# Taking the second norm, the routing and the gates off VectorE in a causal top-32 attention and expert block

## The diff under test

For the first three chunks the second norm leaves VectorE. TensorE adds the residual inside the accumulation (a product with the identity), ScalarE copies the sum out and gathers its row sum (`lift`), GpSimd makes minus the mean, ScalarE squares and sums (`square`), GpSimd makes the inverse root and scales. In the routing, VectorE keeps the maximum (which now comes out negated) and the two instructions that find the top two with their places; GpSimd does the rest. The last residual of the first three chunks is one more product with the identity, and ScalarE copies the result out. The gates and the scaling of the first norm's later quarters go to GpSimd, the second modulation to ScalarE. The places of the pieces in `CHUNK_WORK` and `BESIDE` change with that. The fourth chunk keeps its norm and routing on VectorE.

```diff
-CHUNK_WORK = {(5, 2): (('project', 0),), (6, 0): (('root', 0),), (6, 3): (('norm', 0),), (7, 0): (('router', 0),), ...
-BESIDE = {1: ((4, 'inputs', 0),), 6: ((22, 'norm', 0),), 7: ((4, 'scale', 0), (19, 'logits', 0), (30, 'route', 0)), ...
+CHUNK_WORK = {(5, 2): (('project', 0),), (5, 3): (('lift', 0),), (6, 0): (('square', 0), ('root', 0)), (6, 2): (('norm', 0),),
+              (6, 3): (('router', 0),), (7, 0): (('pick', 0),),
...
+BESIDE = {6: ((26, 'logits', 0),), 7: ((4, 'route', 0),), 10: ((14, 'logits', 1), (26, 'route', 1)),
+          14: ((4, 'logits', 2), (12, 'route', 2))}
...
+            def minus_mean(c):                                     # GpSimd
+                pool.wait_ge(s["lifted"], c + 1)
+                pool.tensor_scalar(nmean2[:, :], sum2[:, :], -1.0 / D, 1.0, ALU.mult, ALU.mult).then_inc(s["ln2"], 1)
+            def scale_2(c):
+                pool.wait_ge(s["squared"], c + 1)
+                pool.tensor_scalar(var2[:, :], ssq2[:, :], 1.0 / D, EPS, ALU.mult, ALU.add).then_inc(s["ln2"], 1)
...
+                pool.tensor_tensor(rstd2[:, :], var2[:, :], minus_half[:, 0:1], ALU.pow).then_inc(s["ln2"], 1)
...
+                pool.tensor_scalar(xn2[:, :], x2[:, c, :], nmean2[:, :], rstd2[:, :], ALU.add, ALU.mult).then_inc(s["xn2_done"], 1)
...
+            def biased_scores(c):
...
+                pool.tensor_tensor(rinv[:, :], rtotal[:, :], minus_one[:, 0:1], ALU.pow).then_inc(s["pick"], 1)
...
+                pool.tensor_scalar(score[:, :], rexp[:, :], rinv[:, :], 1.0, ALU.mult, ALU.mult).then_inc(s["pick"], 1)
...
+                pool.tensor_tensor(rbias[:, :], score[:, :], col("gb"), ALU.add).then_inc(s["route"], 1)
...
+            def pick(c):                                           # cast, two hits, their sum, rw: GpSimd
...
+            def logits_max(c):                                     # VectorE
+                dve.wait_ge(s["log_full"], c + 1)
+                dve.tensor_reduce(rneg[:, :], MID[:, 0:E], AX_X, ALU.max, negate=True).then_inc(s["rneg_done"], 1)
+            def top_two(c):
+                dve.wait_ge(s["route"], c + 1)
+                dve.max(rtop[:, :], rbias[:, :]).then_inc(s["top"], 1)
...
+                dve.max_index(ridx[:, :], rtop[:, :], rbias[:, :]).then_inc(s["top"], 1)
...
-                if st == 2:
-                    gate_rows()                                    # four VectorE instructions; now five of GpSimd after step 1
...
+            def lift(c):                                           # ScalarE
+                act.wait_ge(s["y_full"], c + 1)
+                act.activation(x2[:, c, :], MID, ACT.Copy, accum_out=sum2[:, :]).then_inc(s["lifted"], 1)
+            def square(c):
+                act.wait_ge(s["ln2"], 3 * c + 1)
+                act.activation(xn2[:, :], x2[:, c, :], ACT.Square, bias=nmean2[:, :], accum_out=ssq2[:, :]).then_inc(s["squared"], 1)
+            def finish(c):
+                act.wait_ge(s["y2_full"], c + 1)
+                act.activation(osum[:, c, :], pY[:, 0:D], ACT.Copy).then_inc(s["fin_done"], 1)
...
+                if c < FINAL:                                      # TensorE, output projection
+                    pe.wait_ge(s["xres_ready"], NC_)
+                    pe.matmul(MID, ident[:, :], xres[:, c, :], start=True, stop=False)
+                pe.matmul(MID, OT[:, :], woT_ga[:, :], start=c == FINAL, stop=True).then_inc(s["y_full"], 1)
...
+                if c < FINAL:                                      # TensorE, end of the experts
+                    ins = pe.matmul(pY[:, 0:D], ident[:, :], x2[:, c, :], start=False, stop=True)
```

More of the change, by code:

```diff
@@ L174, in pieces @@
                 yield "slot", st
+        yield "finish", FINAL - 1
 def expert_slots():
@@ L278, in build_program @@
         meanvar2 = sb("meanvar2", [P, 2])
+        nmean1 = sb("nmean1", [P, NQ])
+        sum2 = sb("sum2", [P, 1])
+        nmean2 = sb("nmean2", [P, 1])
+        ssq2 = sb("ssq2", [P, 1])
+        var2 = sb("var2", [P, 1])
+        score = sb("score", [P, E])
         rstd2 = sb("rstd2", [P, 1])
@@ L317, in build_program @@
             wo_ready w2_ready xres_ready
-            stat1 rstd1 rstd2 ln1 xT_full hT_done k_full q_full v_full keys_zeroed k_evac q_evac v_evac qb_first qb_rest zeroed
+            stat1 rstd1 rstd2 nmean1 ln1 lifted squared ln2 rneg_done top pick xT_full hT_done k_full q_full v_full keys_zeroed k_evac q_evac v_evac qb_first qb_rest zeroed
             scores scopied search nmax e1_done e2_done p_done  pt_full pt_evac pv_done o_evac rsum_done rown_done
-            norm_done ot_done OT_evac y_full norm2 xn2_done ln2T_full h2T_done log_full route rexp_done rw_done
+            gate_rows norm_done ot_done OT_evac y_full norm2 xn2_done ln2T_full h2T_done log_full route rexp_done rw_done
             rwT_full rwT_done
@@ L424, in _ @@
             pool.tensor_copy(bv_wide[:, :], col("bv").to_broadcast([P, P])).then_inc(s["wide"], 1)
+            pool.wait_ge(s["c_silu"], 1)
+            pool.tensor_copy(c_wide[:, :], c_silu[:, :].to_broadcast([P, P])).then_inc(s["wide"], 1)
             pool.tensor_scalar(minus_ident[:, :], ident[:, :], -1.0, 0.0, ALU.mult, ALU.add).then_inc(s["consts"], 1)
@@ L430, in _, with gate_rows @@
             root_1(1, NQ)
+            pool.tensor_scalar(nmean1[:, 1:NQ], meanvar1[:, 1:NQ, 0], -1.0, 1.0, ALU.mult, ALU.mult).then_inc(s["nmean1"], 1)
+            pool.wait_ge(s["nmean1"], 1)
+            pool.wait_ge(s["rstd1"], 2)
+            for q in range(1, NQ):
+                pool.tensor_scalar(xn1[:, q, :], xin[:, q, :], nmean1[:, q:q + 1], rstd1[:, q:q + 1], ALU.add, ALU.mult)\
+                    .then_inc(s["ln1"], 1)
+            def gate_rows():
+                pool.wait_ge(s["rows_done"], 1)
+                pool.tensor_scalar(g_sign[:, :, :], rows[:, 0:2, :], 0.0, 2.0, ALU.is_ge, ALU.mult).then_inc(s["gate_rows"], 1)
+                pool.wait_ge(s["gate_rows"], 1)
+                pool.tensor_scalar(g_sign[:, :, :], g_sign[:, :, :], -1.0, 1.0, ALU.add, ALU.mult).then_inc(s["gate_rows"], 1)
+                pool.wait_ge(s["gate_rows"], 2)
+                pool.tensor_tensor(g_size[:, :, :], rows[:, 0:2, :], g_sign[:, :, :], ALU.mult).then_inc(s["gate_rows"], 1)
+                pool.wait_ge(s["gate_rows"], 3)
+                pool.tensor_scalar(g_size[:, :, :], g_size[:, :, :], 0.25, 1.0, ALU.max, ALU.mult).then_inc(s["gate_rows"], 1)
+                pool.wait_ge(s["gate_rows"], 4)
+                pool.tensor_tensor(gates[:, :, :], g_sign[:, :, :], g_size[:, :, :], ALU.mult).then_inc(s["gates_ready"], 1)
             def spread(lo, hi):
@@ L479, in normalise, with last_root @@
                 own_outputs(pool, st).then_inc(s["norm_done"], 1)
[L481 to L484, removed]
+            def last_root():
+                pool.wait_ge(s["norm2"], 4)
+                pool.tensor_tensor(rstd2[:, :], veps2[:, :], minus_half[:, 0:1], ALU.pow).then_inc(s["rstd2"], 1)
+            def minus_mean(c):
+                pool.wait_ge(s["lifted"], c + 1)
+                pool.tensor_scalar(nmean2[:, :], sum2[:, :], -1.0 / D, 1.0, ALU.mult, ALU.mult).then_inc(s["ln2"], 1)
@@ new lines, in _ @@
+            PICKS = 6
+            def biased_scores(c):
+                pool.wait_ge(s["rexp_done"], c + 1)
+                pool.tensor_tensor(rinv[:, :], rtotal[:, :], minus_one[:, 0:1], ALU.pow).then_inc(s["pick"], 1)
+                pool.wait_ge(s["pick"], PICKS * c + 1)
+                pool.tensor_scalar(score[:, :], rexp[:, :], rinv[:, :], 1.0, ALU.mult, ALU.mult).then_inc(s["pick"], 1)
+                pool.wait_ge(s["pick"], PICKS * c + 2)
+                pool.tensor_tensor(rbias[:, :], score[:, :], col("gb"), ALU.add).then_inc(s["route"], 1)
@@ new lines, in pick @@
+            def pick(c):
+                pool.wait_ge(s["top"], 2 * c + 2)
+                pool.tensor_copy(ridf[:, :], ridx[:, 0:2]).then_inc(s["pick"], 1)
+                pool.wait_ge(s["pick"], PICKS * c + 3)
+                pool.tensor_scalar(rhit[:, 0, :], col("iota"), ridf[:, 0:1], 1.0, ALU.is_equal, ALU.mult).then_inc(s["pick"], 1)
+                pool.tensor_scalar(rhit[:, 1, :], col("iota"), ridf[:, 1:2], 1.0, ALU.is_equal, ALU.mult).then_inc(s["pick"], 1)
+                pool.wait_ge(s["pick"], PICKS * c + 5)
+                pool.tensor_tensor(rhit[:, 0, :], rhit[:, 0, :], rhit[:, 1, :], ALU.add).then_inc(s["pick"], 1)
+                pool.wait_ge(s["pick"], PICKS * c + 6)
+                after(pool, s["rwT_full"], c)
+                pool.wait_ge(s["ones"], 5)
+                pool.wait_ge(s["padded"], 3)
+                pool.tensor_tensor(rw[:, 0:E], score[:, :], rhit[:, 0, :], ALU.mult).then_inc(s["rw_done"], 1)
@@ L530, in _ @@
                         next(slots)
+                    elif what == "lift":
+                        minus_mean(i)
                     elif what == "root":
-                        inverse_root(i)
+                        if i == FINAL:
```

(104 more changed lines are left out.)

20 lines of the change are left out of this document (10 added, 10 removed).

## The computation

```
h = layernorm(x) * (1 + ca) + sa
scores = q @ k.T / sqrt(8), causal             # 16 heads of 8
vals, idx = top_k(scores, 32); attn = softmax of those 32 alone
x = x + ga * (attn @ v @ Wo.T + bo)
h = layernorm(x) * (1 + cb) + sb               # the second norm
s = softmax(h @ gate_w.T)                      # 8 experts
idx = top_k(s + gate_b, 2); w = s at idx       # the routing
y = sum of w * expert(h) + shared expert(h)    # silu((h@w1+b1)*(h@w3+b3)) @ w2 + b2
x = x + gb * y
ga = (2*(ga >= 0) - 1) * max(|ga|, 0.25)       # gb likewise
```

## The kernel as it stood

| what | value |
|---|---|
| time, median of 3 | 241.89 us (240.7 to 242.56) |
| span of the profiled execution | 240.0 us |
| TensorE busy | 218.1 us, 91% |
| VectorE busy | 213.2 us, 89% |
| ScalarE busy | 163.4 us, 68% |
| GpSimd busy | 130.7 us, 54% |
| granted TensorE clock, dies 0 and 1 | 0.996, 1.000 |

### Profiler output for the unedited kernel

How to read it: one execution, slowest core, us unless ns; L and a number is a source line. 1 busy time by engine, 2 the same in 40 slices (tenths; PEclk the granted TensorE clock), 3 DMA queues, 4 the chain that set the end, 5 groups by cost and what they waited for, 6 DMA issues and landing times. The chain is left out here.

```text
span 240.0 us, 5568 instructions; the slowest of 8 cores (236.7 to 240.0 us)
## 1 busy us (share of the span) xinstructions
PE 218.1 (91%) x1642; PEld 193.4 (81%) x1642; DVE 213.2 (89%) x867; ACT 163.4 (68%) x515; POOL 130.7 (54%) x259
## 2 busy tenths in 40 slices
PE   7998999899979999999997998979997898897996
PEld 6986787789758888797877886977896897896895
DVE  3589999999999999999999999999999999603684
ACT  2346887767756995877875979766744788554471
POOL 3821999954403766253973666873703686548100
PEclk9999999999999999999999999999998899999999
DMA  4792000000000000000000000000000000000000
GB/s 117 171 290 80 1 1 3 1 4 1 0 0 3 1 3 1 3 0 0 1 4 0 4 11 0 4 0 0 4 0 0 15 1 0 3 0 1 3 11 11
DMA packets 3635, 4.53 MB, mean 19 GB/s; under 512 B 643, under 2 KB 3213, under 8 KB 3606
## 3 DMA queue, kind: packets, MB, share of 16 engines
q1 hardware_dynamic: 3174, 3.87, 5.9%
q10 hardware_dynamic: 432, 0.31, 0.5%
HBM read 3.92 MB, written 0.26 MB: 17 GB/s over the span
## 5 line engine op out<-in xcount | busy, mean ns | idle before, releaser
L572 DVE MATCH_REPLACE8 WORK<-TOPV,WORK 128x48 f32<-128x48 f32 (+29 forms) x180 | 76.5, 432 | 0.0
L564 DVE MAX8 TOPV<-WORK 128x8 f32<-128x48 f32 (+29 forms) x180 | 70.8, 436 | 0.0
L1071 PE MATMUL pO<-VX,PT 128*128 128x128 f32 x320 | 46.6, 278 | 0.7
L1028 PE MATMUL pS<-KT,QB 128*128 128x128 f32 (+24 forms) x116 | 40.2, 428 | 4.7 <-ACT S L800 3.4
L1071 PEld LDWEIGHTS pO<-VX,PT 128*128 128x128 f32 x320 | 40.9, 192 | 2.0 <-ACT PT L835 1.9
L1059 PE MATMUL pT<-minus_ident,WORK 128*128 128x128 f32 x252 | 37.2, 279 | 1.4 <-ACT WORK L827 1.2
L471 POOL TENSOR_TENSOR rsum<-ORAW,minus_one 128x4 f32<-128x4 f32 x15 | 15.2, 1012 | 40.4 <-ACT ORAW L840 40.4
L491 POOL TENSOR_TENSOR fu<-fa,fc 128x128 f32<-128x128 f32 x39 | 17.9, 458 | 31.6 <-ACT fc L902 26.7
L1059 PEld LDWEIGHTS pT<-minus_ident,WORK 128*128 128x128 f32 x252 | 32.4, 193 | 3.2 <-ACT WORK L827 2.9
L835 ACT ACTIVATE PT<-pT 128x128 f32<-128x128 f32 (+3 forms) x64 | 27.9, 437 | 10.1 <-PE pT L1059 8.8
L800 ACT ACTIVATE S<-pS 128x80 f32<-128x80 f32 (+29 forms) x58 | 23.4, 404 | 12.7 <-PE pS L1029 12.7
(11 more groups left out here) (175 smaller groups left out, 452.0 us busy)
## 6 DMA issues: line engine op xcount, KB each, us to landing
w_w<-in_w SPq DMA_DIRECT2D x3, 832.0 KB
w_wmod_cols<-in_wmod_cols ACTq DMA_DIRECT2D x2, 128.0 KB, 4.0
xres<-in_x SPq DMA_DIRECT2D x4, 64.0 KB, 2.9
out<-osum SPq DMA_DIRECT2D x4, 64.0 KB, 1.5
xin<-in_x SPq DMA_DIRECT2D x1, 192.0 KB, 5.0
w_wmod_rows<-in_wmod_rows SPq DMA_DIRECT2D x1, 128.0 KB
xin<-in_x SPq DMA_DIRECT2D x1, 64.0 KB, 2.7
w_ident<-in_ident SPq DMA_DIRECT2D x1, 64.0 KB, 3.3
```

Of the source, the lines that this page charges most:

```text
L564: dve.max(TOPV[:, slot, k, 8 * r:8 * r + 8], src[:, slot, k, 0:n]).then_inc(s["search"], 1)
L572: dve.match_replace(out=WORK[:, slot, k, 0:n], in_to_replace=TOPV[:, slot, k, 8 * r:8 * r + 8], in_values=src[:, slot, k, 0:n], imm_value= ...
L1028: pe.matmul(bank[:, 0:wide], QB[:, j, :, :], KT[:, g, 0:wide], start=True, stop=False)
L1071: ins = pe.matmul(pO[:, VW * k:VW * k + VW], PT[:, H % 2, P * c:P * c + P], VX[:, c, k % NG, :], start=c == 0, stop=c == blocks - 1)
```

## Forecast, written ahead of the run

VectorE was taken to bound the kernel from about 12 us to the search's end near 208 us. The terms summed to 241.9 - 9.3 + 0.7 = 233.3 us, with 230.5 to 237.0 us as the range.

## On the chip

Slower: a run takes 5.9% more time than it did.

The changed kernel takes 256.09 us (median of 4, 255.06 to 256.46) against 242.12 us (240.70 to 242.56) of the kernel before: a ratio of 1.0587, 95% interval 1.0553 to 1.062. It is slower by 14.0 us where 233.3 us was predicted. The profiled execution has a span of 254.4 us.

The account below looks back on a forecast made before the run.

Parts of the forecast that it names:

- what leaves VectorE there shortens the span one for one: From about 12 us to the search's end near 208 us, work leaving VectorE shortens the span equally if TensorE keeps up.
- 9.3 us come off VectorE: For three chunks, 48 instructions of 11.2 us leave VectorE; less some 0.04 us each for overlap, 9.3 us are left.
- 0.7 us for latency and six products: Allowance of 0.7 us against the gain, for six more TensorE products (under 2 us) and a longer chain through three engines.
- the strongest way to the other side: TensorE cannot follow mid-kernel, VectorE stops at nine new waits: 244 us; chance of slower by over 1% was 0.03.
- ScalarE and GpSimd have room: From about 12 us to near 208 us, ScalarE and GpSimd have room while VectorE is busy 24.94 to 25.00 of 25 us.
- the tail isn't shortened: After the search, TensorE's tail from 206 to 215 us stays as long, because the fourth chunk keeps its code.

## Looking back

### Why the prediction was wrong

**The main cause of the measured 14.0 us.** VectorE works its instructions in their order. The change put the two pieces that stayed on it per chunk (the maximum of the logits and the top two) at places in the search where their inputs were not there yet. It stood there 8.98, 7.74 and 4.32 us, 21.0 us in all, with the search behind it ready to run; less the 7.3 us that its lighter load gave back up to the last pair of tiles, this is the 13.7 us by which that pair started later. Two runs show it from both sides. With the changed kernel's work left where it is and only VectorE's places moved later, the kernel took 245.5 us instead of 256.1. With no work moved at all and the old kernel's pieces, those of all engines, put at the change's places, it took 252.4 us instead of 242.2. By the Trainium skill, Trainium Architecture — The Big Picture, section Inside one NeuronCore, each engine has its own instruction stream, and they synchronize only through semaphores. The trace agrees: from 58 to 67 us VectorE executed 0.02 us, while TensorE executed 8.16 us.

**Step: "what leaves VectorE there shortens the span one for one".** This step failed too, and it alone would have made the forecast too good. It rested on VectorE being busy 24.94 to 25.00 us of 25. That shows that its inputs are there in time. It does not show that the others wait for its results. The trace of the kernel before has 1.2 us in which TensorE's products waited for ScalarE's half of the search's result, and 1.8 us in which ScalarE waited for VectorE's maxima (TensorE's wait as the view shows it: total, times, longest):

```profile
PE pT L1059 <- ACT WORK L827: 1.2, 2, 0.8
```

TensorE and ScalarE waited longer for VectorE's pieces of the chunks: TensorE 2.1 us for the scaled norm and 1.7 us for the routing, ScalarE 3.0 us for the negated maximum. At the end VectorE stood 9.6 us for TensorE's last products, not the other way round. With less work for VectorE alone (the fourth round of its search cut to 16 columns in steps 8 to 11, so that the last 8 of the 32 are left out there, and its other pieces left in place) its busy time fell by 8.7 us and the time by 4.2 us, 0.48 for one. With the change's work moved and all long waits removed (places later, gates back on VectorE) the kernel took 241.3 us, 0.3% less than before and 8 us more than forecast: VectorE began its last pair of tiles 4.1 us sooner, TensorE its last score product 2.5 us later (169.17 us against 166.71), and VectorE stood 14.3 us after the search instead of 9.6. So a second chain, in TensorE's order, lies right behind VectorE's. The Trainium skill, in Perfetto Trace Analysis, section Identifying the Most-Contended Engine, has one optimise the engine of highest occupancy first. In windows of 25 us that was VectorE here, at 100%, and its relief was worth 0.48 for one.

**Step: 9.3 us come off VectorE.** The work did go (busy time 213.2 to 205.3 us, 7.9 us), and the gain read from the trace up to the last pair of tiles is 7.3 us. The term was 2 us too large and is not what made the forecast miss. The durations summed to 11.2 us in 48 instructions, and 0.04 us each was taken off for the overlap of neighbours; 7.9 us would be some 0.07 us each. The 0.04 us came from a comparison of two MAX8 in 1.28 us with one of 0.68 us, and the row of 0.68 us is a MATCH_REPLACE8.

**Step: 0.7 us for latency and six products.** This is the step that turned the sign: 0.7 us were allowed, and VectorE stood 21.0 us. The waits were named, and even priced at "a microsecond or more" in the strongest way to the other side, which ended at 244 us, 12 us below the measured time. Their size was off by a factor of about 30 in the sum: I added up short instructions and didn't ask where the other engines stood in their order when VectorE arrived. The trace of the kernel before has that. There the first chunk's maximum was read at 68.8 us, and the product it reads had run at 64.7 us. The place in the search where the change reads it came up at 59.9 us in that trace, and at 58.0 us in the changed kernel, whose VectorE had less to do. Making the logits earlier did little: with no work moved and all pieces put at the change's places the product still ran at 63.5 us. From projection to scaled norm the chain now passes ScalarE, GpSimd, ScalarE and GpSimd, where it passed VectorE, GpSimd and VectorE, and in the changed kernel the product ran at 66.6 us.

**Step: "ScalarE and GpSimd have room".** Over the whole span, yes (68% and 54%). Where the gates went, no: GpSimd was busy 24.4 us of 25 between 25 and 50 us already. Its five instructions for the gates took 4.05 us there, against 1.43 us of VectorE's four. The input of the first chunk's projection was done at 51.8 us instead of 48.9, TensorE waited 2.1 us for it, and the gates' move is worth 3.7 us of the 14.0, since with only the gates back on VectorE the kernel took 252.4 us. The Trainium skill, GPSIMD Engine Reference, section Performance versus the Vector engine, has GpSimd 1.96 times as slow as VectorE in an fp32 addition of two tensors with 2,048 elements a row. Here, with 256 elements a row, GpSimd's product of two tensors took 726 ns and VectorE's maximum of two 426 ns, 1.7 times; the scaling of the second norm took 449 ns against 358 ns, 1.25 times, and the gates as a whole 2.8 times.

**Step: the tail isn't shortened.** Right: from the start of the last pair of tiles to the end it is 44.2 us before and 44.4 us after.

**What stays open.** Which of the moved pieces makes TensorE's order 2.5 us later once the waits are gone was not taken apart: six more products, ScalarE's 4.1 us of copies and sums with their accumulator reads, and GpSimd's short stands all lie in it. How much of the 21.0 us comes from the places and how much from the longer chain is not split further than by the run with no work moved (9.6 us of such waits) and by the gates (3.7 us). Nor was the gate work tried alone on GpSimd in the kernel before.

### What to carry to other kernels

An engine that is 100% busy is a bound only if someone waits for what it makes: before pricing its relief one for one, look at how long the others stand for its results, and how long it stands for theirs at the end. When work moves to another in-order engine, the instructions that stay behind need new places. Read from the trace of the old kernel at what time each input was ready and at what time the new place comes up; here 64.7 us against 59.9 us would have told of a stop of about 5 us at the first of the new places alone. A hand-over has two sides: too early a place stops the engine that takes (8.98 us), too late a place stops the engine that goes on from there (GpSimd 5.23 us, TensorE 3.06 us behind it).

### What the runs showed of the hardware

- GpSimd's TENSOR_SCALAR is not of one price. Over the same 128x256 elements the form with a comparison took 1,101 ns and that with a maximum 1,078 ns, while that with an addition and a multiplication took 409 ns. VectorE's forms with the comparison and the maximum took 290 and 292 ns.
- The stops of VectorE went with a lower granted clock of TensorE some microseconds later. In the changed kernel the granted clock was 1.00 while VectorE stood from 118 to 126 us and TensorE still had work. Then TensorE itself stood 4.29 us, for a copy by ScalarE, which had stood for VectorE, and the clock was 0.66 over the stretch from 126 us. Likewise it was 0.53 from 196 us, behind 2 us (194 to 196) in which TensorE was busy 0.20 us:

```profile
118.00:126.00 8.00, 7.19 (x55) 5.99 (x53) 0.26 (x2) 4.56 (x19) 6.13 (x15) 1.00 0.00 1
126.00:136.00 10.00, 6.26 (x25) 4.87 (x26) 10.00 (x35) 5.10 (x15) 6.34 (x17) 0.66 0.01 2
...
196.00:202.00 6.00, 5.36 (x26) 4.96 (x26) 6.00 (x16) 2.95 (x11) 2.42 (x5) 0.53 0.00 0
```
```profile
129.74 1.78 PE L1089 MATMUL pS<-KT,QB 128*128 128x432 f32 x2 [4.29 <-ACT S L835]
```

  Such a fall is not the change's alone: in the kernel before, TensorE was busy 0.54 us between 182 and 184 us, and the clock was 0.55 in the next 2 us. Over the whole span the mean granted clock of the two dies is 0.959 and 0.960, against 0.996 and 1.000 before, and with all long waits met it lies between 0.993 and 1.000 again on every core. The Trainium skill, TensorE: Matmul & The Clock Gate, section What's actually happening, has the clock at 1.2 GHz when the engine has been idle and at 2.4 GHz when it has been busy; the trace agrees, with 0.50 of 2.4 GHz between 130 and 134 us, behind TensorE's stop of 4.29 us. What the lower clock cost was not measured by itself. The clock was 1.00 in all three of VectorE's long waits, and the part after the last pair of tiles took as long as before (44.4 us against 44.2), so no large share of the loss is seen there.
